# Waits for constants at their first use, and edge preparation beside the first gathers, in a two-layer graph kernel

**Trace summary.** How to read it: one execution, slowest core, us unless ns; L and a number is a source line. 1 busy time by engine, 2 the same in 40 slices (tenths; PEclk the granted TensorE clock), 3 DMA queues, 4 the chain that set the end, 5 groups by cost and what they waited for, 6 DMA issues and landing times.

```text
span 8586.1 us, 80134 instructions
## 1 busy us (share of the span) xinstructions
PE 5341.2 (62%) x15268; PEld 2661.4 (31%) x15268; DVE 3588.2 (42%) x4605; ACT 1768.0 (21%) x2866; POOL 6309.8 (73%) x6572
## 2 busy tenths in 40 slices
PE   6777777777777777777325555555555555555551
PEld 3333333333333333333212222222222222222220
DVE  5544454544444454455623333333333333333333
ACT  2111111111111111111102222222222222222220
POOL 2777777777777777777777777777777777777777
PEclk9999999999999999999855555555555555555555
DMA  2333333333333333333112222222222222222221
GB/s 75 92 90 90 90 91 91 92 90 90 90 90 92 91 92 90 90 90 91 43 42 78 77 80 77 78 77 79 79 77 78 77 79 79 78 77 78 78 79 43
DMA packets 480577, 695.77 MB, mean 81 GB/s; under 512 B 147672, under 2 KB 149364, under 8 KB 480304
## 3 DMA queue, kind: packets, MB, share of 16 engines
q1 hardware_dynamic: 265390, 480.09, 16.5%
q0 software_dynamic: 214592, 215.35, 12.3%
q10 hardware_dynamic: 578, 0.13, 0.0%
HBM read 373.59 MB, written 321.09 MB: 81 GB/s over the span
## 4 chain that ended last, share of the span: by engine, by line
POOL 60%; issue 27%; DMA 5%; PE 5%; DVE 2%; POOLq 1%; ACT 0%; ACTq 0%; DVEq 0%; SPq 0%
POOL got_sb L383 56%; DMA got_sb<-node_table,idx_sb 5%; PE psum L595 3%; POOL agg_sb L396 2%; POOL agg_sb L411 1%; POOL first_rows L404 1%; PE psum L575 0%; POOLq L192 0%; DVE idx_sb L817 0%; PE psum L564 0%; PE psum L591 0%; DMA b2n_row<-in_b2n 0%; DVE msg_sb L838 0%; DVE h_sb L751 0%; DVE sq_sb L753 0%
## 5 line engine op out<-in xcount | busy, mean ns | idle before, releaser
L383 POOL DMA_INDIRECT got_sb<-node_table,idx_sb x6256 | 5921.4, 947 | 2141.8 <-issue 1943.1
L595 PE MATMUL psum<-ident,got_sb 128*128 128x128 f32 x3128 | 870.7, 434 | 2130.6 <-DMA got_sb<-node_table,idx_sb 2130.6
L595 PEld LDWEIGHTS psum<-ident,got_sb 128*128 128x128 f32 x3128 | 559.8, 217 | 2807.7 <-issue 1476.3
L620 PE MATMUL psum<-hid_sb,W2e_sb 128*128 128x512 f32 x782 | 810.6, 1139 | 603.9 <-DVE hid_sb L763 603.9
L951 DVE TENSOR_TENSOR_SCAN held_sb<-psum,held_sb,eT_sb 128x512 f32<-128x512 f32 x390 | 500.1, 1282 | 1039.5 <-ACT eT_sb L523 1039.5
L958 DVE TENSOR_TENSOR hid_sb<-held_sb,psum 128x512 f32<-128x512 f32 x391 | 269.0, 688 | 1357.6 <-PE psum L595 1357.6
L595 PE MATMUL psum<-ident,run_sb 128*128 128x128 f32 x3128 | 829.5, 421 | 2.1 <-DVE run_sb L970 2.1
L616 PE MATMUL psum<-attr_sb,W1e_sb 64*128 64x512 f32 x782 | 809.8, 1137 | 4.9 <-DMA attr_sb<-in_attr_streams 4.9
L718 PE MATMUL psum<-act_sb,W_sb 128*128 128x512 f32 x782 | 748.7, 1061 | 0.1
L468 ACT ACTIVATE rows_sb<-psum 128x512 f32<-128x512 f32 x782 | 459.9, 588 | 1325.3 <-PE psum L595 1325.3
L529 ACT ACTIVATE act_sb<-hid_sb 128x512 f32<-128x512 f32 x391 | 246.0, 629 | 2184.7 <-DVE hid_sb L958 2184.7
(11 more groups left out here) (125 smaller groups left out, 3913.8 us busy)
## 6 DMA issues: line engine op xcount, KB each, us to landing
scan_rows<-rows_sb SPq DMA_DIRECT2D x782, 256.0 KB, 2.3
got_sb<-node_table,idx_sb POOLq DMA_INDIRECT x6256, 2.4
first_rows<-zeros SPq DMA_DIRECT2D x391, 256.0 KB, 2.1
held_in<-first_rows SPq DMA_DIRECT2D x391, 256.0 KB, 2.6
attr_sb<-in_attr_streams SPq DMA_DIRECT2D x391, 128.0 KB, 2.6
seg_sb<-same_row SPq DMA_DIRECT2D x1564, 1.0 KB
node_table<-agg_sb SPq DMA_DIRECT2D x10, 560.0 KB
agg_sb<-scan_rows,last_idx POOLq DMA_INDIRECT x200, 2.8
```

What stands on the lines that cost most here:

```text
L383: pool.indirect_dma_start(got_sb[k][:, (2 * j + s) * D:(2 * j + s + 1) * D], None, table, bass.IndirectOffsetOnAxis(ap=idx_sb[k][:, s * J ...
L595: last = pe.transpose(bank[b][:, j * P:(j + 1) * P], rows(j), ident[:, :])
L620: pe.matmul(bank[1][:, :], W2e_sb[:, :], hid_sb[:, :], start=True, stop=True).then_inc(e_mm, 1)
```

**Old kernel.**

| what | us |
|---|---|
| median of 3 runs (lowest, highest) | 8587.62 (8580.78, 8588.9) |
| the profiled execution, its time | 8588.22 |
| its span in the trace | 8586.1 |
| GpSimd busy (73% of the span) | 6309.8 |
| of it the gathers, 6256 of 947 ns each | 5921.4 |
| PE busy (62%) | 5341.2 |
| VectorE busy (42%) | 3588.2 |
| edge preparation, same-destination array: L790, L791, L794 | 3.41, 0.15, 0.97 |
| edge preparation, halves: L795, L797, L799, L800 | 1.78, 1.79, 1.79, 3.32 |
| weight difference, L788 | 0.21 |
| first gather starts | 147.88 |

**Reference program.**

```python
h = relu(layernorm(x))
x_t = leaky_relu(h @ W1n + b1n) @ W2n + b2n              # node MLP: the prologue
e_t = leaky_relu(edge_attr @ W1e + b1e) @ W2e + b2e
agg = segment_sum(x_t[src] * e_t * dp_scale, dst)
x = x + layernorm(h + agg * res_w) * gamma + beta
h = relu(layernorm(x))
e = concat([h[dst], h[src] - h[dst]])
out = x + segment_max(relu(e @ W1 + b1) @ W2 + b2, dst)  # 0 for nodes without edges
```

**Modification.** The wait of VectorE for the five node constants moves from ahead of the first chunk to ahead of its first use of b2n; TensorE's moves to ahead of its first use of W1n. The preparation of the same-destination array moves from beside groups of the first chunk to after the last group, that of the halves from beside groups of the second chunk to after the first edge MLP's leaky relu, ahead of the loop over tiles. The store of the array moves behind the stores of the table.

```diff
--- before.py
+++ after.py
@@ -260,13 +260,13 @@
             const(beta_row[:, :], beta.partition_broadcast(NP))
             const(scales[:, 0:1], res_w.partition_broadcast(NP))
             const(scales[:, 1:2], dp_scale.partition_broadcast(NP))
-            sp.wait_ge(prep_step, 2)
-            sp.dma_start(same_row.rearrange("(p c) -> p c", p=P), same_sb[:, :]).then_inc(same_stored, 16)
             for ch in range(NCH):
                 sp.wait_ge(n0_xt, (ch + 1) * GPC)
                 cols = slice(ch * CH * D, (ch + 1) * CH * D)
                 for a, b in ((0, 112), (112, NP)):
                     sp.dma_start(node_view(node_table)[a:b, cols], agg_sb[a:b, cols]).then_inc(table_stored, 16)
+            sp.wait_ge(prep_step, 2)
+            sp.dma_start(same_row.rearrange("(p c) -> p c", p=P), same_sb[:, :]).then_inc(same_stored, 16)
             sp.wait_ge(same_stored, 16)
             sp.wait_ge(pool_const, 1)
 
@@ -543,7 +543,6 @@
         @block.tensor
         def _(pe):
             pe.wait_ge(pool_ready, 4)
-            pe.wait_ge(node_const_in, 16 * N_NODE_CONSTS)
 
             def transposes(q, h_ready, h_count, hT, tp):
 
@@ -579,6 +578,8 @@
             for q in range(NG + 2):
                 if q < NG:
                     transposes(q, n0_act, K0A * (q // GPC + 1), n0_hT, n0_tp)
+                if q == 1:
+                    pe.wait_ge(node_const_in, 16 * N_NODE_CONSTS)
                 if 0 < q <= NG:
                     n0_first(q - 1)
                 if q > 1:
@@ -771,33 +772,33 @@
                 V.tensor_tensor(blocks(agg_sb, q * GB, GB), bank[6 + q % 2][0:NP, 0:GB * D].rearrange("p (c d) -> p c d", d=D),
                                 over_c(b2n_row, GB), ALU.add).then_inc(n0_xt, 1)
 
-            dve.wait_ge(node_const_in, 16 * N_NODE_CONSTS)
-
             def n0_group(step, g):
                 if step >= 2:
                     q = (step - 2) * GPC + g
                     n0_hidden(q)
+                    if q == 1:
+                        dve.wait_ge(node_const_in, 16 * N_NODE_CONSTS)
                     if q:
                         n0_rows(q - 1)
 
-            def prepare(n):
-
-
-                if n == 0:
-                    dve.wait_ge(const_in, 16 * N_CONSTS)
-                    V.tensor_tensor(Wab_sb[:, 0:D], Wab_sb[:, 0:D], Wab_sb[:, D:2 * D], ALU.subtract).then_inc(weights_ready, 1)
-                    dve.wait_ge(dst_in, 32)
-                    V.tensor_tensor(same_sb[:, 1:HC], dst_sb[:, 1:HC], dst_sb[:, 0:HC - 1], ALU.is_equal)
-                    V.tensor_tensor(same_sb[:, 0:1], dst_sb[:, 0:1], prev_sb[:, :], ALU.is_equal).then_inc(prep_step, 1)
-                if n == 1:
-                    dve.wait_ge(prep_step, 1)
-                    V.tensor_scalar(same_sb[:, :], same_sb[:, :], 2.0, -1.0, ALU.mult, ALU.add).then_inc(prep_step, 1)
-                    V.tensor_scalar(quot_sb, dst_sb, 1.0 / NC, -(NC - 1) / (2.0 * NC), ALU.mult, ALU.add).then_inc(prep_step, 1)
-                    dve.wait_ge(prep_step, 3)
-                    V.tensor_scalar(quot_sb, quot_sb, ROUND, ROUND, ALU.add, ALU.subtract).then_inc(prep_step, 1)
-                    dve.wait_ge(prep_step, 4)
-                    V.tensor_copy(hi_sb[:, :], quot_sb).then_inc(prep_step, 1)
-                    V.scalar_tensor_tensor(lo_sb[:, :], quot_sb, -float(NC), dst_sb, ALU.mult, ALU.add).then_inc(prep_step, 1)
+            def prepare_masks():
+
+                dve.wait_ge(dst_in, 32)
+                V.tensor_tensor(same_sb[:, 1:HC], dst_sb[:, 1:HC], dst_sb[:, 0:HC - 1], ALU.is_equal)
+                V.tensor_tensor(same_sb[:, 0:1], dst_sb[:, 0:1], prev_sb[:, :], ALU.is_equal).then_inc(prep_step, 1)
+                dve.wait_ge(prep_step, 1)
+                V.tensor_scalar(same_sb[:, :], same_sb[:, :], 2.0, -1.0, ALU.mult, ALU.add).then_inc(prep_step, 1)
+
+            def prepare_halves():
+
+                V.tensor_scalar(quot_sb, dst_sb, 1.0 / NC, -(NC - 1) / (2.0 * NC), ALU.mult, ALU.add).then_inc(prep_step, 1)
+                dve.wait_ge(prep_step, 3)
+                V.tensor_scalar(quot_sb, quot_sb, ROUND, ROUND, ALU.add, ALU.subtract).then_inc(prep_step, 1)
+                dve.wait_ge(prep_step, 4)
+                V.tensor_copy(hi_sb[:, :], quot_sb).then_inc(prep_step, 1)
+                V.scalar_tensor_tensor(lo_sb[:, :], quot_sb, -float(NC), dst_sb, ALU.mult, ALU.add).then_inc(prep_step, 1)
+                dve.wait_ge(const_in, 16 * N_CONSTS)
+                V.tensor_tensor(Wab_sb[:, 0:D], Wab_sb[:, 0:D], Wab_sb[:, D:2 * D], ALU.subtract).then_inc(weights_ready, 1)
 
             for step in range(NCH + 2):
                 n0_group(step, 0)
@@ -808,8 +809,6 @@
                     n0_group(step, 1)
                 for g in range(2, GPC):
                     n0_group(step, g)
-                    if g == 3 and step >= 2:
-                        prepare(step - 2)
             n0_rows(NG - 1)
             dve.wait_ge(idx_in, 16)
 
@@ -818,7 +817,7 @@
 
             copy_idx(0, 0, idx_ready)
             copy_idx(1, 1, idx_ready)
-            dve.wait_ge(prep_step, 6)
+            prepare_masks()
             dve.wait_ge(pool_step, 6)
             dve.wait_ge(n0_xt, NG)
             V.tensor_copy(iota_ps, iota_i[:, :]).then_inc(iota_ready, 1)
@@ -859,6 +858,8 @@
                 V.tensor_tensor(counts[:, :], counts[:, :], bank[5][0:NP, 0:NC], ALU.add).then_inc(hist_added, 1)
 
             edge_hidden(0)
+            prepare_halves()
+            dve.wait_ge(prep_step, 6)
             supertiles(dve, layer0)
```

**Estimate beforehand.** Gathers at GpSimd's pace take two thirds of the time, unchanged; the change acts on the serial prologue ahead of them. Sum: 8587.6 - 12 (start) - 5.8 (halves) + 3 (losses), written as 8572.5 us; range 8565 to 8581.

**Outcome.** The kernel needs nearly the same time, 0.15% less.

The changed kernel took 8575.05 us, the median of 22 runs (8572.52 to 8580.42), against 8588.25 us before (22 runs, 8580.78 to 8591.78): 13.2 us less. The ratio is 0.9985 with a 95% interval of 0.9979 to 0.9992, so it is faster, by less than 0.2%. The profiled execution has a span of 8573.1 us.

What follows compares the result with a forecast made beforehand.

Steps and rivals of the forecast that it cites:

- The start: Serial prologue: VectorE begins the first chunk near 6.5 us instead of 18.66, so all moves up by about 12 us.
- The halves: Prologue: the second stretch of groups, which held them (8.7 us), took 27.27 against 21.44 us; 5.8 us come back.
- the first part of the same-destination array: Prologue, stretch of groups at 21.44 us: it hid behind TensorE's groups, so nothing comes back for it.
- both terms: Prologue ahead of the first gather: about 12 us from the earlier start and 5.8 from the halves, 17.8 won.
- The messages of tile 0: After the table's last row: 25 us, from 5 for the array, 4 store, 7 load and MLP, 8.7 halves; before, 17.6.
- a wait of about 1 us for the indices of tile 2: Start of the tile loop: GpSimd wants these indices at about 25 us and waits about 1 us; later tiles catch up.
- the array's store, the loads and the first edge MLP up to its leaky relu: Between the array and the halves: 4 us to store the array, 7 for load and MLP.
- some 2 us more: First gathers: VectorE's copies and scalar operations, 1.8 us each, slow the descriptors of gathers beside them; some 2 us lost.
- a loss of 3 us in all: After the prologue: about 1 us waiting for tile 2's indices plus some 2 us of slowed gathers, +3 in the sum.
- The way to the other side: Tile loop: array's store and late messages make gathers wait several tiles, 25 us against 17.8 won, 8595 us; slower 0.04.

**Why the prediction was nearly right, and where its step failed.**

The main cause of the measured 13.2 us is the earlier start of VectorE. Before, it waited until 18.66 us for the broadcast of b2n, one of the node constants, which it needs only two chunks later; after, it starts at 6.70 us with the first chunk of x. With the waits for the constants moved alone, and all edge preparation left in the prologue, the kernel took 12.6 us less than the kernel before on a second chip, at the ratio that the whole change had on the first (0.9985 both times).

- The start was forecast to come about 12 us earlier, from the bytes moved by 18.66 us. It came 11.96 us earlier. Right.
- The halves (the high and low half of each destination) were forecast to give back 5.8 us to the prologue, and the first part of the same-destination array nothing, because it had hidden behind TensorE's groups. The stretch that had held the halves, and the array's last step of 0.97 us, fell from 27.27 to 21.44 us; in it TensorE had stood idle 5.67 us for VectorE. The stretch that had held the array's first part kept its 21.44. With both terms the first gather starts 17.67 us earlier, at 130.21 instead of 147.88 us (forecast: 17.8). Right.
- The messages of tile 0, the first eight gathers, were forecast 25 us after the last row of the node table, and a wait of about 1 us for the indices of tile 2, the third eight. They came 23.5 us after it (148.72 less 125.18): the array's store, the loads and the first edge MLP up to its leaky relu, put at 11 us without a row behind them, took 9.7 (from the array's end at 130.16 to the first of the halves at 139.88). The wait did not come: tile 2 began at 156.17 us, and its indices had been copied at 149.31. Even without the 5.8 us by which the gathers ahead were late, tile 2 would have begun at about 150.4 us, a microsecond after its indices. The term of 1 us came to nothing.
- The step that failed is the size of the loss beside the gathers: "some 2 us more" for VectorE's copies and scalar operations, in a loss of 3 us in all. The loss was 5.8 us, all of it in stretched gathers: from the first to the sixteenth they took 24.71 us instead of 18.93. I had taken the operations for a partial slowdown; a gather that starts while one of them runs ends only after it, and the first of the three, which started in one scalar operation, only after the next one too. The fourth one, with two inputs from SBUF, the on-chip memory (3.41 us), which the forecast did not count, holds one too. With the four moved between the last groups of the prologue instead, the twelfth gather starts 13.9 us after the first and not 19.6, and the kernel gains 17.0 us on the second chip, 4.4 more than with the waits alone. With the cast of the halves repeated twice (3.6 us more) the gathers fell back by another 3.35 us.
- The way to the other side, gathers that wait on indices for several tiles, did not happen: no gather of edges in the whole trace waited longer than 0.31 us for them, where 0.30 usually passes between two.

So the halves' move won 5.7 us and lost 5.8, a zero that neither the median nor the page shows; the forecast had it at a gain of nearly 3 us. The forecast's own sum gives 8572.8 us and not the 8572.5 written; the measured 8575.05 is 2.5 us above the latter. That it is so near is in part luck: behind the stretched gathers 11.9 us of the gain were left, and 1.4 us more came near the end of the profiled execution, where a gather that had been held by an operation with two inputs from SBUF before (2.65 us) was not held after (1.20 us), by a few hundredths of a microsecond in their starts.

The Trainium skill, in its page "SBUF — State Buffer", section "Who interferes with whom", states that VectorE shares a pair of SBUF ports with GpSimd: copies, casts and scalar operations in two-port modes take it for the whole instruction, and an operation with two SBUF inputs holds off a GpSimd instruction that reads SBUF, while one with a single such input outside these modes does not. The traces agree: 3.25, 2.21 and 3.02 us for the gathers beside operations of the first two kinds, and 0.94 us beside a sum of 3.41 us with one input. It also states that the order of issue decides who waits, and the traces bear that out: a gather that began 0.14 us ahead of a short two-input operation took 0.94 us; one that began 0.27 us after the start of such an operation (with the halves in the prologue) took 1.24. That it is this port is the page's reading; the runs show only which operations stop a gather, and for how long.

**What to carry to other kernels.**

Put each wait at the first use of what it waits for: here a small broadcast that was issued beside large loads let VectorE go 12 us later than the data that it needed first. Before work is moved "beside" GpSimd's gathers, look at its form as well as at its engine's idle time: on the path of gathers here, two long scalar operations, a cast and an operation with two inputs from SBUF, 8.8 us in all, cost 5.8 us, and two more casts, 3.6 us, cost 3.35. Read a change with two parts at a point behind both (here the seventeenth gather), since a gain of 5.7 us at the first gather may be gone sixteen gathers later.

**What was not expected of the hardware.**

The same kernel before ran with two granted clocks of TensorE on the second chip: a mean of about 0.77 of full speed in 8 of the 19 runs and about 0.54 in 11, without a difference in time (medians 8579.8 and 8579.5 us). In one trace of the 0.53 kind, that of the kernel with the halves in the prologue, the clock of layer 0's loop was 0.50, the lower of the two levels (1.2 of 2.4 GHz), where the changed kernel's was 1.00; yet the recorded busy time of TensorE in it, whose ends are modelled, differs by little, and GpSimd was busy with gathers for nearly as long in both. That kernel:

```profile
190.00:4100.00 3910.00, 2931.79 (x8115) 1386.74 (x8113) 1946.33 (x2705) 761.11 (x1159) 2916.56 (x3081) 0.50 0.31 91
```

In the changed kernel, the same window:

```profile
190.00:4100.00 3910.00, 2929.53 (x8093) 1383.45 (x8094) 1974.83 (x2699) 760.27 (x1158) 2923.22 (x3085) 1.00 0.34 91
```

The counts of gathers in it, the last but three of the numbers, are 3081 and 3085. So for this kernel, most of whose time goes by gathers, a granted clock of half went with no longer time, and why it was granted stays open.
